# Second attention: exponentials of one bank taken from PSUM by ScalarE, and another order of the routing-table writes

## What was changed

The exponentials of the first bank's eight heads are taken by ScalarE straight from PSUM, one instruction a head with the negated maximum as bias; VectorE subtracts only in the second bank, and its exponential stays one instruction of 512 columns. In ScalarE's order the exponentials stand before the copies of the transposed tiles, and the normalisation of the incoming tile before the copy of the transposed probabilities. TensorE's next scores wait for the eight exponentials too. The tiles are grouped 3, 3, 3, 2, 1, 1, 2, 1 instead of 4, 3, 3, 2, 1, 2, 1; the first table writes of a group come before the layer-norm factor in GpSimd's queue. The last gate copy comes earlier in its iteration, and `KEEP_E` is 29 instead of 40.

```diff
-    KEEP_X, KEEP_H, KEEP_E = (7, 8), (12, 20), 40
+    KEEP_X, KEEP_H, KEEP_E = (7, 8), (12, 20), 29
-    GROUPS = ((0, 4), (4, 7), (7, 10), (10, 12), (12, 13), (13, 15), (15, 16))
+    GROUPS = ((0, 3), (3, 6), (6, 9), (9, 11), (11, 12), (12, 13), (13, 15), (15, 16))
-    SUM_AT = [t1 + 4 if t1 < 12 else t1 + 3 for _, t1 in GROUPS]
+    SUM_AT = [t1 + 4 if t1 < 9 else t1 + 3 for _, t1 in GROUPS]
...
# GpSimd: put(t) is the two indirect DMAs of a tile behind slots_ready
+                for t in range(NT):
+                    t0, t1 = GROUPS[GROUP_OF[t]]
+                    if it == RANK_AT[GROUP_OF[t]] and t == t0:
+                        put(t)
                 t = it - 1
                 if 0 <= t < NT:
                     rstd(4, t, t + 1, 1e-5, rs3_ready)
...
-                    if it == RANK_AT[GROUP_OF[t]] + (t - t0) // 3:
+                    if it == RANK_AT[GROUP_OF[t]] + (t - t0) // 3 and t > t0:
+                        put(t)
...
# TensorE, attention_scores
                 if t >= 1:
+                    pe.wait_ge(half_exp1, t)
                     pe.wait_ge(diff1, t)
...
# ScalarE
             def exponentials(t):
+                u = t % 2
+                act.wait_ge(nmax1, t + 1)
+                for h in range(HC1):
+                    last = nc.scalar.activation(EB[:, u, h * S2:(h + 1) * S2], PS[0][:, h * S2:(h + 1) * S2], ACT.Exp,
+                                                bias=nmax[:, u, h:h + 1])
+                last.then_inc(half_exp1, 1)
                 act.wait_ge(diff1, t + 1)
-                nc.scalar.activation(EB[:, t % 2], EB[:, t % 2], ACT.Exp).then_inc(exp1, 1)
+                nc.scalar.activation(EB[:, u, 512:1024], EB[:, u, 512:1024], ACT.Exp).then_inc(exp1, 1)
...
# ScalarE, one iteration: the order of its steps
-  factor of a group, XN(it-2), probabilities' copy(it), xn_t(it+4), queries' copy(it+2), gate copy(it-3), x2T(it+3), x3T(it-2), exponentials(it+1)
+  factor of a group, XN(it-2), xn_t(it+4), probabilities' copy(it), queries' copy(it+2), gate copy(it-3), exponentials(it+1), x2T(it+3), x3T(it-2)
...
# VectorE, masked_scores
-                for r in range(2):
-                    last = V.tensor_reduce(nmax[:, u, r * HC1:(r + 1) * HC1], S3[r], AX.X, ALU.max, negate=True)
-                link(last)
-                for r in range(2):
-                    last = V.tensor_tensor(E3[:, r], S3[r],
-                                           nmax[:, u, r * HC1:(r + 1) * HC1].unsqueeze(2).to_broadcast([P, HC1, S2]),
-                                           ALU.add)
-                last.then_inc(diff1, 1)
+                V.tensor_reduce(nmax[:, u, 0:HC1], S3[0], AX.X, ALU.max, negate=True).then_inc(nmax1, 1)
+                link(V.tensor_reduce(nmax[:, u, HC1:2 * HC1], S3[1], AX.X, ALU.max, negate=True))
+                V.tensor_tensor(EB[:, u, 512:1024].rearrange("p (h k) -> p h k", h=HC1), S3[1],
+                                nmax[:, u, HC1:2 * HC1].unsqueeze(2).to_broadcast([P, HC1, S2]),
+                                ALU.add).then_inc(diff1, 1)
```

More of the change, by code:

```diff
@@ L331, in flamingo_kernel @@
         diff1 = sem("diff1")
+        nmax1 = sem("nmax1")
+        half_exp1 = sem("half_exp1")
         exp1 = sem("exp1")
@@ L657, in _, with put @@
             rstd(3, NT - GT, NT, 1e-5, rs2_ready)
+            def put(t):
+                if t == 0:
+                    pool.wait_ge(prefilled, 16 * 3)
+                pool.wait_ge(slots_ready, GROUP_OF[t] + 1)
+                for k in range(2):
+                    nc.gpsimd.indirect_dma_start(
+                        out=table[:, :], out_offset=bass.IndirectOffsetOnAxis(ap=slot[:, k, t:t + 1], axis=0),
+                        in_=pair[:, k, t], in_offset=None).then_inc(paired, 16)
             for it in range(-4, NT + 7):
@@ L1309, in _ @@
                         nc.scalar.activation(rt[:, 1, t0:t1], rt[:, 0, t0:t1], ACT.Exp).then_inc(dexp_out, 1)
+                tq, tg = it + 2, it - 3
+                if it == NT + 1:
+                    act.wait_ge(gate_ps, tg + 1)
+                    nc.scalar.activation(gs[:, 0, tg], PS[5][:, D:D + E], ACT.Copy).then_inc(gate_ready, 1)
                 t = it - 2
@@ L1313, in _ @@
                     normalise(XN[:, t], X[:, t], 4, t).then_inc(xn3_ready, 1)
+                t = it + 4
+                if 0 <= t < NT:
+                    act.wait_ge(rs2_ready, t // GT + 1)
+                    if t >= 2:
+                        act.wait_ge(x2_tr, t - 1)
+                    normalise(xn_t[:, t % 2], X[:, t], 3, t).then_inc(xn2_ready, 1)
                 t = it
@@ L1321, in _ @@
                     last.then_inc(p1T_ready, 1)
[L1322 to L1330, removed]
+                if 0 <= tg < NT and it != NT + 1:
                     act.wait_ge(gate_ps, tg + 1)
@@ L1339, in _ @@
                     last.then_inc(q1_ready, 1)
-                if 0 <= tg < NT:
+                if 0 <= tg < NT and it != NT + 1:
                     nc.scalar.activation(gs[:, 0, tg], PS[5][:, D:D + E], ACT.Copy).then_inc(gate_ready, 1)
+                if 0 <= it + 1 < NT:
+                    exponentials(it + 1)
                 t2, t3 = it + 3, it - 2
@@ L1356, in _ @@
                                          ACT.Copy).then_inc(x3T_ready, 1)
-                if 0 <= it + 1 < NT:
-                    exponentials(it + 1)
             fetch(ACT.Gelu, 2)
@@ L1755, in masked_scores @@
                     dve.wait_ge(p1_tr, t - 1)
-                E3 = EB[:, u].rearrange("p (r h k) -> p r h k", r=2, h=HC1)
                 S3 = [PS[r][:].rearrange("p (h k) -> p h k", h=HC1) for r in range(2)]
-                for r in range(2):
-                    last = V.tensor_reduce(nmax[:, u, r * HC1:(r + 1) * HC1], S3[r], AX.X, ALU.max, negate=True)
-                link(last)
-                for r in range(2):
-                    last = V.tensor_tensor(E3[:, r], S3[r],
-                                           nmax[:, u, r * HC1:(r + 1) * HC1].unsqueeze(2).to_broadcast([P, HC1, S2]),
-                                           ALU.add)
-                last.then_inc(diff1, 1)
+                V.tensor_reduce(nmax[:, u, 0:HC1], S3[0], AX.X, ALU.max, negate=True).then_inc(nmax1, 1)
[3 more added lines that the diff above has]
+                                ALU.add).then_inc(diff1, 1)
             dve.wait_ge(prefilled, 16 * 3)
@@ L1883, in _ @@
                         slots(g)
-                        if SUM_AT[g] == t1 + 3:
-                            weights(g)
+                        weights(g)
                     if it == t1 + 4 == SUM_AT[g]:
@@ L1902, in _ @@
                 for g, (t0, t1) in enumerate(GROUPS):
-                    if it == RANK_AT[g] and SUM_AT[g] > t1 + 3:
-                        weights(g)
                     if it == t1 + 3 < SUM_AT[g]:
```

## The program it belongs to

```python
q, k, v = _proj(query, wq, bq), _proj(key, wk, bk), _proj(value, wv, bv)   # 16 heads of 16
scores = jnp.einsum('bhqd,bhkd->bhqk', q, k) / jnp.sqrt(jnp.float32(DK))
scores = jnp.where(mask[:, None, :, :] == 0, -jnp.inf, scores)
p_attn = jax.nn.softmax(scores, axis=-1)
x = jnp.einsum('bhqk,bhkd->bhqd', p_attn, v)
...
scores = xt @ gate_w
ew, ei = jax.lax.top_k(scores, K)          # 2 of 8 experts
ew = jax.nn.softmax(ew, axis=-1)
...
h = jax.nn.gelu(jnp.einsum('td,edf->etf', xt, w1) + b1[:, None, :], approximate=False)
o = jnp.einsum('etf,efd->etd', h, w2) + b2[:, None, :]
y = _layernorm(xt[None, :, :] + o, ln_g[:, None, :], ln_b[:, None, :])
out = jnp.einsum('et,etd->td', wE, y)
```

## The kernel as it stood

| what | us |
|---|---|
| time, median of 3 runs | 572.74 |
| the profiled execution, its own time | 572.06 |
| its span in the trace | 570.1 |
| VectorE busy in the span | 440.4 |
| ScalarE busy in the span | 346.0 |
| the reciprocal that heads VectorE's iteration, starts of seven early tiles | 260.21, 266.02, 271.63, 277.33, 283.04, 288.74, 294.44 |
| the same, starts of later tiles | 302.31, 317.52, 325.16, 332.51, 339.68, 347.22, 354.54, 361.54 |
| end of the last tile's statistics on VectorE | 367.68 |
| six table writes of one iteration on GpSimd, start of the first and of the last | 362.30, 368.74 |
| start of the very last table write on GpSimd | 385.19 |

### Its profile

How to read it: one execution, slowest core, us unless ns; L and a number is a source line. 1 busy time by engine, 2 the same in 40 slices (tenths; PEclk the granted TensorE clock), 3 DMA queues, 4 the chain that set the end, 5 groups by cost and what they waited for, 6 DMA issues and landing times.

```text
span 570.1 us, 11497 instructions
## 1 busy us (share of the span) xinstructions
PE 430.8 (76%) x2961; PEld 335.5 (59%) x2961; DVE 440.4 (77%) x2033; ACT 346.0 (61%) x927; POOL 330.8 (58%) x571
## 2 busy tenths in 40 slices
PE   3565486676862798779997987529999999999900
PEld 2354364545541333358885865414999999999900
DVE  6899999999987489868999999860466666566626
ACT  3676688676772798627774564122777777777600
POOL 7376767777765153564321644573477777777630
PEclk9985676676655999789998998658999999999965
DMA  8960210100000000039910000001132222222139
GB/s 240 232 149 20 54 27 21 37 21 19 1 1 1 1 0 2 1 97 362 374 38 21 11 25 16 21 10 38 40 77 68 68 72 75 76 74 66 56 116 353
DMA packets 49806, 42.49 MB, mean 75 GB/s; under 512 B 29288, under 2 KB 43280, under 8 KB 49360
## 3 DMA queue, kind: packets, MB, share of 16 engines
q1 hardware_dynamic: 44256, 29.40, 17.6%
q0 software_dynamic: 4768, 10.28, 5.8%
q10 hardware_dynamic: 720, 2.10, 0.9%
HBM read 32.07 MB, written 9.70 MB: 73 GB/s over the span
## 4 chain that ended last, share of the span: by engine, by line
DVE 57%; PE 11%; issue 10%; POOL 9%; ACT 5%; DVEq 3%; DMA 3%; POOLq 0%; SPq 0%; ACTq 0%
PE bank L713 9%; DVE R L1452 7%; DVE EPB L1458 6%; DVE oT L1879 5%; POOL rsx L698 4%; DVE wT L1954 3%; DVE nmax L1759 3%; DVE o_t L1943 3%; DVE st L1967 2%; DVEq L1941 2%; DVE EPB L1762 2%; DMA WR<-result 2%; POOL rsx L697 2%; DVE tmp L1962 2%; DVE EPB L1490 2%
## 5 line engine op out<-in xcount | busy, mean ns | idle before, releaser
L713 PEld LDWEIGHTS bank<-xT,EPB 128*128 128x128 f32 x624 | 75.6, 192 | 3.5 <-issue 1.5
L713 PE MATMUL bank<-xT,EPB 128*128 128x128 f32 x624 | 76.1, 275 | 1.1 <-ACT xT L1386 1.1
L713 PE MATMUL bank<-R,K 128*128 x312 | 73.6, 380 | 0.0
L713 PEld LDWEIGHTS bank<-R,K 128*128 128x128 f32 x312 | 56.3, 190 | 6.1
L1954 DVE SCALAR_TENSOR_TENSOR wT<-tmp,mvx,R 128x256 f32<-128x256 f32 x39 | 19.7, 506 | 43.8 <-POOL rsx L698 43.8
L1452 DVE MAX8 R<-EPB 128x8 f32<-128x32 f32 x512 | 51.9, 176 | 1.5 <-ACT EPB L1137 1.4
L706 POOL DMA_INDIRECT wT<-tokens,tab x39 | 41.5, 1064 | 16.2 <-DMA tab<-slot_table 8.7
L484 POOL TENSOR_SCALAR rs<-mv 128x1 f32<-128x1 f32 (+1 forms) x68 | 16.2, 238 | 59.2 <-DVE mv L1413 33.2
L691 POOL DMA_INDIRECT result<-wT,tab x39 | 40.2, 1030 | 12.1 <-issue 10.6
L1383 ACT ACTIVATE EPB<-WR 128x1024 f32 x39 | 42.0, 1077 | 6.3 <-DVE tile_r L1931 6.1
L485 POOL TENSOR_TENSOR rs<-rs,minus_half 128x1 f32<-128x1 f32 (+1 forms) x68 | 41.6, 612 | 5.7
(11 more groups left out here) (270 smaller groups left out, 1261.1 us busy)
## 6 DMA issues: line engine op xcount, KB each, us to landing
WR<-in_fside_Bx8xSxS_dram SPq DMA_DIRECT2D x16, 256.0 KB, 3.1
WR<-in_L_ffn_w_dram SPq DMA_DIRECT2D x2, 2048.0 KB, 12.9
R<-in_L_ffn_w_dram SPq DMA_DIRECT2D x2, 2048.0 KB, 21.3
X<-in_x_dram SPq DMA_DIRECT2D x4, 512.0 KB, 6.0
tokens<-XN SPq DMA_DIRECT2D x16, 128.0 KB
WR<-result SPq DMA_DIRECT2D x3, 512.0 KB, 7.1
WR<-result ACTq DMA_DIRECT2D x3, 512.0 KB, 7.5
out_dram<-X SPq DMA_DIRECT2D x3, 512.0 KB, 6.1
```

The source lines that it names most:

```text
L713: return nc.tensor.matmul(out, lhsT, rhs, start=start, stop=stop)
```

## Forecast, written ahead of the run

The prediction took VectorE to set the loop's pace, with ScalarE taking over in early tiles, and GpSimd's table writes to delay the end. It summed +2 - 4 - 4.5 = -6.5 us to 566 us, range 560 to 572.5.

## Timing with the edit

Faster: a run takes 0.82% less time than it did.

The changed kernel took 568.92 us (median of 5 runs, 566.71 to 570.25) where the kernel before took 572.63 us (median of 5 in the same comparison). The ratio is 0.9918, with a 95% interval of 0.9894 to 0.9943; 0.82% of 572.6 us is 4.7 us. The two medians differ by 3.7 us, which lies inside the interval too (3.3 to 6.1 us). The profiled execution has a span of 566.9 us against 570.1 us.

A forecast was written before the change was run, and what follows sets the result against it.

The forecast's parts named there:

- the end: End of the stage, hand-over to the experts: earlier tile list and shorter fillers together gain about 4.5 us.
- the later tiles: Second attention's loop, where routing work has been added: some eight tiles, with room on ScalarE, gain 0.5 us each (-4 us).
- the early tiles: Start of the second attention's loop: ScalarE at 6.1 us paces some seven tiles, losing 0 to 0.4 us each (+2 us).
- The eight exponentials: ScalarE, each tile of the loop: eight activations of 64 columns take at most 2.3 us, at 0.28 us each.
- one subtraction less: VectorE, each tile of the loop: one of two subtractions taking 1.29 us together goes, saving about 0.65 us.
- the tile list: End of the stage: last tile's statistics no longer wait behind six table writes, so the list comes 2.1 us earlier.
- The table: GpSimd at the stage's end: 14 instead of 18 late writes at 1.26 us, so complete about 5 us earlier.
- The eleven fillers that go: TensorE before the experts: fillers shorter by eleven matmuls at 0.21 us, worth 2.3 us.
- The feared way to the other side: Loop: ScalarE paces all tiles at 6.8 us or more, loop loses 10 us, giving 578 us; slower had chance 0.09.

## Afterwards

### Why the prediction was right in size at the end and wrong in the later tiles

**The main cause.** The gain is made at the end of the stage, not in the loop. In the kernel before, the last layer-norm factor stood behind six table writes in GpSimd's queue and started 2.09 us after its statistics were ready; now it starts 0.09 us after them. So the list of the experts' tiles (`tile_r`), for which TensorE's filler matmuls wait, comes 2.1 us sooner after the last reciprocal of the loop (19.49 us instead of 21.60). Behind that factor 8 instead of 12 table writes are left, and the first gather is issued 3.5 us earlier (388.08 instead of 391.54 us), which is what lets the eleven fillers go. In the loop, from the first to the last reciprocal, the kernel takes 101.9 us against 101.3. But the end cannot be had for nothing: the new order of the routing work, run with the old exponentials, lengthened the loop to 104.65 us, and the kernel stayed where it was (ratio 0.9997); the exponentials alone brought nothing either (1.0013, loop 101.38 us). Together they give 0.9918. The parts of the new order (the groups, the first writes ahead of the factor, the earlier last gate copy, and VectorE's earlier computing of some groups' weights, which the diff above leaves out) were only run together, so what each brings is not shown. The list is ready 13.3 us after the start of the last factor in both kernels: what it gained lies ahead of that factor.

**Right in size, and partly by luck: the early tiles.** Forecast was that ScalarE, with up to 1.7 us more work a tile, would come to 6.1 us and pace the early tiles, which would lose 0 to 0.4 us each, 2 us in all. Five early tiles went from 28.53 to 30.40 us, 0.37 each. But ScalarE's own work came to about 5.67 us a tile, no more than the 5.70 us that a tile took before. The tile takes 6.0 us because ScalarE waits twice for TensorE (0.32 us) while TensorE's next scores wait for the eight exponentials (they start 0.10 us after their end); the forecast had no such ring in it, and no run takes it apart. The eight exponentials were bounded by 2.3 us and took 1.76, one every 0.20 us (from 272.31 us to the start of the next instruction at 273.88). The Trainium skill ("VectorE: DVE Perf Modes", section on the TRN2 errata) gives a ScalarE instruction that reads PSUM 172 cycles and one for each column, at 1.2 GHz; for 64 columns that is an estimate of 0.197 us, and the trace agrees with 0.196. By the same rule two copies of 256 columns from PSUM, which have no bias operand, would start 0.357 us apart (an estimate); here they started 0.26 us apart (286.40 and 286.66 us), so the rule holds for these exponentials and not for every ScalarE instruction on PSUM.

**Wrong: the new grouping was put at no cost in the loop.** Forecast was that some eight later tiles gain 0.5 us each (-4 us), because VectorE has one subtraction less. From the sixth reciprocal to the last the time went from 72.80 to 71.48 us, only -1.3. The forecast counted the subtraction that goes, and not that two more groups now do their choosing and summing in one iteration, ahead of the next tile's maxima, and that the routing work starts a tile earlier. With the new order and the old exponentials the same stretch took 76.14 us, 3.3 us more than before; the exponentials then took it to 71.48, 4.7 us less. So the saving was of the forecast's size, and the term that is missing is the 3.3 us. Of the last nine tiles seven do run at 6.6 to 7.1 us, where 7.0 to 8.1 was usual; the two tiles of these groups take 8.57 and 8.22 us. The timeline of the changed kernel for the first:

```profile
333.16 1.74 DVE L1892 RECIPROCAL oT<-bank 128x256 f32<-128x256 f32 x1
...
335.27 0.17 DVE L1813 TENSOR_SCALAR gT<-gT 128x24 f32<-128x24 f32 x1
...
337.55 0.54 DVE L1844 TENSOR_TENSOR msum<-msum,mb 128x8 bf16<-128x8 bf16 x3
338.12 0.69 DVE L1774 TENSOR_REDUCE nmax<-bank 128x8 f32<-128x512 f32 x1
...
338.85 1.75 ACT L1313 ACTIVATE EPB<-bank,nmax 128x64 f32<-128x64 f32 x8 [1.87 <-DVE nmax L1774]
...
341.27 0.19 PE L721 MATMUL bank<-mb,upper_b 128*128 128x24 bf16 x1 [2.60 <-DVE mv L1430]
...
341.73 1.76 DVE L1892 RECIPROCAL oT<-bank 128x256 f32<-128x256 f32 x1
```

The routing work fills 335.27 to 338.09 us, the maxima stand behind it, and ScalarE (1.87 us) and TensorE (2.60 us) wait in turn. When this group was moved so that it sums one iteration later, its tile took 6.92 us, which shows that this work makes the tile long; but most of the time only moved, to the tile after next (9.12 us) and behind the late writes at the end, and the kernel was no faster (0.9935). The earlier start of the routing work also made the sixth tile 6.94 instead of 5.70 us (with the exponentials alone it took 5.98).

**Right: the end.** Forecast was that the tile list comes 2.1 us sooner, and it is 2.11. Its cause is the one named: the last factor starts 0.09 us behind its statistics instead of 2.09. The table was to be complete "about 5 us earlier" and its last write starts 3.0 us earlier (382.18 instead of 385.19 us), because GpSimd now waits for what VectorE prepares for the writes (`pair`). The changed kernel's table, in the view by tile, has as the releasers of GpSimd's idle time before its 32 writes:

```profile
its engine sat idle before it (us, times) until:
  DVE pair L1877: 11.3, 6
  issue: 7.3, 26
```

In the kernel before VectorE's part in this was 0.6 us: there the writes stood in a queue. The eleven fillers that go were put at 2.3 us; with 40 of them in the changed kernel the experts' first transpose came 10.38 us after the list instead of 7.93, which is 2.45, and the kernel's ratio was 0.9958 instead of 0.9918.

**The sum.** Forecast +2 - 4 - 4.5 = -6.5 us; from the profiles +0.55 (the loop: +1.87 early, -1.32 later) - 2.11 (the list) - 3.45 (list to the first gathered transpose) = -5.0 us, and the ratio says -4.7. The later tiles brought 2.7 us less than forecast and the end 1.1 us more. Of this surplus 1.0 us comes from the fillers' own time: with 40 fillers, too, the changed kernel had its first gathered transpose 10.38 us after the list instead of 11.38, because the forty took 10.49 us instead of 11.31. Nothing in the change is shown to cause that, so it is luck that it narrowed the miss. The feared way to the other side was that ScalarE paces all tiles at 6.8 us; the early ones take 6.0, and later ones 6.6 to 7.1 where VectorE is the fuller engine.

### What to carry to other kernels

Where two engines take turns at the limit, moving work from one to the other is worth little by itself: ask what the time it frees could carry, here routing work that makes the table complete earlier. In-order queues have to be read as lists of who stands in front of whom: six writes ahead of a 0.24 us factor cost 2.1 us at the end, and a block of routing work ahead of two maxima costs two idle engines. Fillers that keep an engine's clock up are sized by what they wait for, so shorten them only together with that: eleven fewer alone made this kernel 0.3% slower.

### What the runs showed of the hardware that was not expected

A wait of TensorE can cost more behind it than in itself. With eleven fillers less and nothing else in the kernel before, TensorE waited 2.49 us for rows where it had run fillers; that put off the first gathered transpose by only 0.13 us after the list (11.51 us instead of 11.38). But the granted clock behind it was 0.80 and then 0.63 in windows of 3 us, partly at 1.2 GHz, where it had been 1.00; sixteen products took 3.43 us instead of 2.02, and the stage from the first gathered transpose to the end 177.61 instead of 175.58 us. The Trainium skill ("TensorE: Matmul & The Clock Gate", Part 1) says that the array is gated to 1.2 GHz when it has been idle; this trace agrees.

The same fillers do not always take the same time: 40 took 11.31, 10.98 and 10.49 us in three kernels, 29 took 8.01, 8.45, 8.96 and 9.25 in four, because the granted clock rises at a different point in them (from 386 to 389 us it was 0.62 in the kernel before and 0.93 in the changed one, whose fillers began within 0.01 us of each other). Each is one execution, so a stretch that holds the fillers can differ by a microsecond without a cause in the kernel.
